# First batch of a graph-convolution kernel: the second operator's scaling, transposes and x products moved behind the fold of the norm

## The chip, the cores and the metric

The kernel runs on all 8 cores of one Trainium2 chip. Each core takes 16 of the 128 graphs; nothing is exchanged between cores. The metric is the device time in microseconds (us) of the slowest core.

## The reference

For each graph, with H = (adj != 0) and w the first row of adj:

```python
xw = jnp.einsum('ncd,hd->nch', x, W)
Dn = jnp.einsum('nce,ne->nc', H, w);  Dn = jnp.where(Dn > 0, 1.0 / Dn, 0.0)
Be = H.sum(axis=1);                   Be = jnp.where(Be > 0, 1.0 / Be, 0.0)
m = Be[:, :, None] * jnp.einsum('nce,nch->neh', H, xw)
out = Dn[:, :, None] * jnp.einsum('nce,neh->nch', H, m) + b
...
h = layer_norm(relu(hypergraph_conv(x, adj, W1, b1)), gamma, beta)
y = hypergraph_conv(h, adj, W2, b2) + x
x = layernorm(x + y)
```

x is 128 graphs of 128 nodes and 512 features, the hidden layer has 1024, adj is 128 x 128 per graph. Both convolutions of a graph use one operator G = D^-1 H B^-1 H^T.

## The kernel before

**Batches.** A core works through 4 batches (NB) of 4 graphs (GB). A batch has 512 columns, 128 nodes of each graph. Products run on TensorE as float32r, each factor split into a high and a low part (names ending in h and l), three products for one: high by high, low by high, high by low.

**A batch on TensorE.** First the hidden layer: 8 hidden tiles (HT) of 128 features, each 12 products into one of three banks p_main (`hidden`). Then the projection of each graph (`project`, graph i, 8 hidden tiles of 3 products each, 24 in all) into p_main or, for the last graph, p_stat. In between stand other pieces, placed by `between_terms` (named by graph and hidden tile) and by the body:

- the operator of the next batch: `operator` (H by beht_w into the banks p_prep and p_stat), the denominators (`scale_operator` on VectorE: dsafe, above, counts, dinv, drec, g_sums), the scaling into g_sb (two graphs on VectorE, two on ScalarE in `scale_last_graphs`), `transpose_operator` (four transposes into p_prep and p_stat), and `copy_gt` on ScalarE, which writes gt. `split_gt` makes gth (ScalarE) and gtl (VectorE) of gt for the current batch's aggregation;
- the x products of the next batch, `aggregate_x(b + 1, dt)`: 4 products of G^T by x per tile dt, float32, alternating between two banks p_at. ScalarE copies the high part (ath) and VectorE makes the low part (atl), both in `split_at`;
- the norm's statistics: ScalarE's relu leaves rh, rr and the squares rq, VectorE makes rl and adds up rr and rq in `sums`. After the last tile `sum_blocks` reduces them twice to block_sums, and the fold (`statistics`, one product of 128x32) spreads them over the partitions. VectorE's `first_norm` makes mean and variance (negmean1, var1) of them and GpSimd rstd1;
- the aggregation of each graph's result, `aggregate_y`: VectorE's `centre` writes centred, ScalarE scales it to yh, VectorE's `split_y` makes yl, then three products by gth and gtl go to the bank p_agg. There is one p_agg: the next graph's aggregation waits until VectorE's `add_residual` has read it (semaphore t_ready). `piece_statistics` (bn_stats), `graph_statistics` (bn_aggr) and `graph_variance` follow, then GpSimd and ScalarE finish the output (`last_norm`);
- the residual, 2x + b2 plus a beta term (`residual`, `add_beta_term`), on VectorE.

**The first batch** has more work: W1 and W2 are split on their way in, p_agg collects the column sums of W2 (`add_column_sums`, copied to cbb), and eight steps of `add_beta` collect W2 beta, which `weight_beta` multiplies by ones in p_prep; ScalarE copies it to wbb. Its schedule is in T_AT, FOLD_AT, BETA_AT and Y_AT. In each pair the first number is the graph, the second the hidden tile behind which the piece stands, both counted from 0.

**Order.** Every engine's order is written by hand, engine by engine; each has one queue and runs in order. A semaphore wait holds everything behind it on that engine.

## Time and profile before

| | us |
|---|---|
| median of 3 runs | 231.4 (231.36 to 231.74) |
| profiled execution, slowest core, first to last instruction | 229.6 |
| the other cores | 227.7 to 229.4 |
| TensorE busy | 219.1 |
| VectorE busy | 176.6 |
| ScalarE busy | 112.8 |
| GpSimd busy | 23.9 |

The profiled execution is one run of the program; its time is given as the span of its slowest core. Busy times of TensorE are of pipelined products, whose ends are modelled: the distance from one start to the next tells more than the duration. Every core shows the same waits in the first batch.

### The profile page before, as it was taken

To read this page: it belongs to the slowest core of one execution; us is meant where nothing else is said; L and a number is where in the kernel's file an instruction comes from. 1 tells how busy PE (TensorE), PEld (TensorE's weight loads), DVE (VectorE), ACT (ScalarE), POOL (GpSimd) and SP (SyncE) were. 2 spreads that over 40 slices of the span, in tenths; PEclk is the share of its full clock that TensorE was granted. 3 is DMA by queue.
4 is the path that set the end of the run, shared out by engine and by line. 5 is a ranking of instruction groups with operands and counts; after the bars stand their busy time and mean duration, and the time that the engine had idled before them with its cause. 6 is when DMAs were issued, how large, how long until landed. Compare 5 with 4: busy or idle time off the path is not lost.

```text
span 229.6 us, 3955 instructions; the slowest of 8 cores (227.7 to 229.6 us)
## 1 busy us (share of the span) xinstructions
PE 219.1 (95%) x1075; PEld 183.8 (80%) x1075; DVE 176.6 (77%) x409; ACT 112.8 (49%) x188; POOL 23.9 (10%) x41
## 2 busy tenths in 40 slices
PE   7999999999999999999999999999999999999960
PEld 7788888878877888888888888888888888888940
DVE  5569999896688799968667599948667588856971
ACT  3358989522232996703135796613135797302240
POOL 1000000001022220001012230001012130010220
PEclk9999999999999999999999999999999999999995
DMA  7999415000000009203200013000000012000023
GB/s 150 246 296 237 130 46 186 1 0 0 3 0 1 0 21 286 108 0 110 77 0 0 3 56 130 0 3 0 0 1 0 4 69 114 1 3 1 0 91 91
DMA packets 6501, 14.15 MB, mean 62 GB/s; under 512 B 592, under 2 KB 1104, under 8 KB 6096
## 3 DMA queue, kind: packets, MB, share of 16 engines
q1 hardware_dynamic: 5632, 12.60, 18.0%
q10 hardware_dynamic: 848, 1.31, 2.1%
q8 instruction: 9, 0.15, 0.3%
q14 instruction: 12, 0.10, 0.1%
HBM read 9.71 MB, written 4.19 MB: 61 GB/s over the span
## 4 chain that ended last, share of the span: by engine, by line
PE 74%; DVE 10%; issue 7%; ACT 4%; POOL 1%; DVEq 0%; POOLq 0%; ACTq 0%
PE p_main L353 9%; PE p_main L358 9%; PE p_main L354 9%; PE p_main L497 7%; PE p_main L499 7%; PE p_main L498 7%; PE p_at L345 7%; PE p_main L392 3%; PE p_stat L497 2%; PE p_stat L498 2%; PE p_stat L499 2%; PE p_agg L303 2%; PE p_agg L447 1%; PE p_agg L450 1%; PE p_agg L448 1%
## 5 line engine op out<-in xcount | busy, mean ns | idle before, releaser
L353 PE MATMUL p_main<-ath,w1h 128*128 128x512 f32 x120 | 47.0, 392 | 0.0
L358 PE MATMUL p_main<-atl,w1h 128*128 128x512 f32 x120 | 46.7, 389 | 0.0
L354 PE MATMUL p_main<-ath,w1l 128*128 128x512 f32 x120 | 46.7, 389 | 0.0
L497 PE MATMUL p_main<-w2h,rh 128*128 128x512 f32 x96 | 38.1, 397 | 0.0
L499 PE MATMUL p_main<-w2h,rl 128*128 128x512 f32 x96 | 37.5, 390 | 0.0
L498 PE MATMUL p_main<-w2l,rh 128*128 128x512 f32 x96 | 37.4, 390 | 0.0
L688 ACT ACTIVATE yh<-centred,small 128x512 fp32r<-128x512 f32 x15 | 10.9, 723 | 53.1 <-DVE centred L944 43.3
L1041 DVE TENSOR_TENSOR rl<-rr,rh 128x512 fp32r<-128x512 f32 x32 | 22.1, 689 | 8.2 <-ACT rr L605 8.2
L600 ACT ACTIVATE rh<-p_main,vectors_sb 128x512 fp32r<-128x512 f32 x32 | 21.8, 680 | 9.7 <-PE p_main L358 8.9
L358 PEld LDWEIGHTS p_main<-atl,w1h 128*128 128x128 f32 x120 | 22.5, 188 | 4.7
L354 PEld LDWEIGHTS p_main<-ath,w1l 128*128 128x128 f32 x120 | 22.5, 188 | 4.6
L353 PEld LDWEIGHTS p_main<-ath,w1h 128*128 128x128 f32 x120 | 22.5, 188 | 4.6
L605 ACT ACTIVATE rr<-p_main,vectors_sb 128x512 f32<-128x512 f32 x32 | 21.8, 681 | 0.0
L609 ACT ACTIVATE rq<-rr 128x512 f32<-128x512 f32 x32 | 20.2, 633 | 2.9
L499 PEld LDWEIGHTS p_main<-w2h,rl 128*128 128x128 f32 x96 | 18.0, 188 | 3.9
L498 PEld LDWEIGHTS p_main<-w2l,rh 128*128 128x128 f32 x96 | 18.1, 188 | 3.6
L497 PEld LDWEIGHTS p_main<-w2h,rh 128*128 128x128 f32 x96 | 18.0, 188 | 3.5
L581 ACT ACTIVATE ath<-p_at 128x512 fp32r<-128x512 f32 x16 | 9.4, 596 | 21.0 <-PE p_at L345 21.0
L975 DVE SCALAR_TENSOR_TENSOR yl<-centred,small,yh 128x512 fp32r<-128x512 f32 x15 | 11.3, 752 | 9.8 <-ACT yh L688 8.5
L1167 POOL TENSOR_TENSOR small<-small,neghalf 128x1 f32<-128x1 f32 x15 | 9.7, 649 | 80.7 <-DVE small L1008 80.7
L885 DVE TENSOR_TENSOR sums<-sums,rr 128x512 f32<-128x512 f32 x24 | 16.4, 683 | 0.0
L345 PE MATMUL p_at<-gt,x_sb 128*128 128x128 f32 x128 | 16.2, 278 | 0.0
(163 smaller groups left out, 357.9 us busy)
## 6 DMA issues: line engine op xcount, KB each, us to landing
x_sb<-x SPq DMA_DIRECT2D x3, 1024.0 KB, 6.5
out<-t_sb SPq DMA_DIRECT2D x3, 1024.0 KB, 4.6
x_sb<-x SPq DMA_DIRECT2D x4, 256.0 KB, 7.4
x_sb<-w2t SPq DMA_DIRECT2D x1, 1024.0 KB, 13.0
resid<-w1t SPq DMA_DIRECT2D x2, 512.0 KB, 14.6
t_sb<-w2t SPq DMA_DIRECT2D x1, 1024.0 KB, 9.8
adjt_sb<-adjt SPq DMA_DIRECT2D x3, 256.0 KB, 2.7
out<-t_sb SPq DMA_DIRECT2D x3, 256.0 KB, 3.8
```

The costliest lines, as they stand in the source:

```text
L345: last = pe.matmul(p_at[dt % 2][:, g * P:(g + 1) * P], x_ring[b % 2][:, dt, g], gt[:, g], start=True, stop=True)
L353: pe.matmul(p_main[ht % MAIN][:], w1h[:, dt, cols], ath[:, dt], start=dt == 0, stop=False)
L354: pe.matmul(p_main[ht % MAIN][:], w1l[:, dt, cols], ath[:, dt], start=False, stop=False)
L358: last = pe.matmul(p_main[ht % MAIN][:], w1h[:, dt, cols], atl[:, dt], start=False, stop=dt == DT - 1)
L497: pe.matmul(acc, rh[:, ht, rows], w2h[:, ht, piece.cols], start=ht == 0, stop=False)
L498: pe.matmul(acc, rh[:, ht, rows], w2l[:, ht, piece.cols], start=False, stop=False)
L499: last = pe.matmul(acc, rl[:, ht, rows], w2h[:, ht, piece.cols], start=False, stop=ht == HT - 1)
L600: act.activation(rh[:, ht], p_main[ht % MAIN][:], ACT.Relu, bias=bias).then_inc(rh_ready, 1)
L605: act.activation(rr[:, ht % RS], p_main[ht % MAIN][:], ACT.Relu, bias=bias).then_inc(r_ready, 1)
L609: act.activation(rq[:, ht % RS], rr[:, ht % RS], ACT.Square).then_inc(q_ready, 1)
L885: dve.tensor_tensor(sums[:, 0], sums[:, 0], rr[:, ht % RS], ALU.add).then_inc(sum_steps, 1)
L1041: dve.tensor_tensor(rl[:, ht], rr[:, ht % RS], rh[:, ht].bitcast(F32), ALU.subtract)\
```

## The change

It touches the first batch and, in one place each, the second operator's scaling on VectorE and ScalarE.

- TensorE: the transposes of the second operator move from behind the sixth hidden tile of the first graph to behind the seventh of the third. The fold keeps its place behind the fourth hidden tile of the second graph, goes to p_agg in place of p_prep and no longer waits for gt. The first two x products of the second batch move from behind the fold to the end of the third graph, the last two from there to the end of the fourth. The beta product goes to p_at[0] and one hidden tile later; the first graph's aggregation moves to behind the fourth graph's first hidden tile, the second's to behind its seventh.
- ScalarE: split_gt, scale_last_graphs and copy_gt move behind the last relu and the copy of cbb; all four graphs of the second operator are scaled there.
- VectorE: the first two residuals, split_gt and the denominators move behind the block sums. What follows in the first batch is written out in a new function, finish_first.
- From the third operator on, VectorE scales its two graphs next to each other behind drec.

```diff
-        T_AT, FOLD_AT, BETA_AT, Y_AT, EARLY_BETA = (0, 5), (1, 3), (2, 2), ((2, 5), (3, 3)), 3
+        T_AT, FOLD_AT, BETA_AT, Y_AT, EARLY_BETA = (2, 6), (1, 3), (2, 3), ((3, 0), (3, 6)), 3
...
-                    if not last_batch:
+                    if not first and not last_batch:
                         aggregate_x(b + 1, 0)
                         aggregate_x(b + 1, 1)
...
-                    if i == 2 and not last_batch:
+                    if i == 2 and first:
+                        pe.wait_ge(wbb_ready, 1)
+                        aggregate_x(b + 1, 0)
+                        aggregate_x(b + 1, 1)
+                    if i == (3 if first else 2) and not last_batch:
                         aggregate_x(b + 1, 2)
                         aggregate_x(b + 1, 3)
...
+                if b == 1:
+                    for g in range(HALF):
+                        last = act.activation(g_sb[:, g], s_and_d[0][:, g, :P], ACT.Copy, scale=drec[:, g:g + 1])
+                    last.then_inc(g_first_ready, 1)
...
                     act.activation(cbb[:], p_agg[:], ACT.Copy).then_inc(cbb_ready, 1)
-                    split_at(b + 1, 0)
-                    split_at(b + 1, 1)
+                    split_gt(b)
                     act.wait_ge(beta_steps, HT)
                     act.activation(sum_high, beta_sum, ACT.Copy).then_inc(sum_high_ready, 1)
+                    scale_last_graphs(b + 1)
                     act.wait_ge(w2beta_done, 1)
-                    act.activation(wbb[:], p_prep[:], ACT.Copy).then_inc(wbb_ready, 1)
+                    act.activation(wbb[:], p_at[0][:], ACT.Copy).then_inc(wbb_ready, 1)
+                    copy_gt(b + 1)
...
+            def finish_first(of_batch):
+                split_gt(0)
+                centre(0, of_batch[0])
+                centre(0, of_batch[1])
+                residual(0, 0)
+                residual(0, 1)
+                split_y(of_batch[0])
+                split_at(1, 0)
+                split_at(1, 1)
+                split_y(of_batch[1])
+                add_beta_term(0, 0)
+                residual(0, 2)
+                add_residual(0, of_batch[0])
+                piece_statistics(of_batch[0])
+                add_beta_term(0, 1)
+                graph_statistics(of_batch[0])
+                graph_variance(0, 0)
+                centre(0, of_batch[2])
+                residual(0, 3)
+                split_y(of_batch[2])
+                add_residual(0, of_batch[1])
+                piece_statistics(of_batch[1])
+                split_at(1, 2)
+                split_at(1, 3)
...
-                        if ht == 6:
-                            residual(b, 0)
...
-                    if ht == 3:
+                    if ht == 3 and not first:
                         split_gt(b)
-                    if ht == 5 and not last_batch:
+                    if ht == 5 and not first and not last_batch:
                         scale_operator(b + 1)
...
                     for ht in range(HT // 2, HT):
                         add_beta(ht)
-                        if ht == HT - 3:
-                            residual(b, 1)
+                    scale_operator(1)
                     split_sum()
-                else:
-                    residual(b, 2)
+                    first_norm(b)
+                    finish_first(of_batch)
+                    return
```

On TensorE, around the fold in the second graph of the first batch (L497 to L499 are the projection's three products, L425 the fold, L345 the x products), before:

```order
L499 MATMUL p_main<-w2h,rl 128x512
L425 MATMUL p_prep<-block_sums,fold 128x32
L345 MATMUL p_at<-gt,x_sb 128x128 x8
L497 MATMUL p_main<-w2h,rh 128x512
L498 MATMUL p_main<-w2l,rh 128x512
```

and there now (L499 to L501 are the projection, L427 the fold):

```order
L501 MATMUL p_main<-w2h,rl 128x512
L427 MATMUL p_agg<-block_sums,fold 128x32
L499 MATMUL p_main<-w2h,rh 128x512
L500 MATMUL p_main<-w2l,rh 128x512
L501 MATMUL p_main<-w2h,rl 128x512
```

The x products have left the fold's side, and the fold writes p_agg.

On TensorE, from the seventh hidden tile of the fourth graph to the second batch's first hidden product, now (L347 are x products, L449 to L452 the third graph's aggregation, L355 the hidden layer); before, L447 to L450 followed the last L499 directly, and no x products stood there:

```order
L501 MATMUL p_stat<-w2h,rl 128x512
L347 MATMUL p_at<-gt,x_sb 128x128 x8
L449 MATMUL p_agg<-yh,gth 128x512
L450 MATMUL p_agg<-yh,gtl 128x512
L452 MATMUL p_agg<-yl,gth 128x512
L355 MATMUL p_main<-ath,w1h 128x512
```

The last x products now stand ahead of the third aggregation, and the hidden layer that reads them stands behind it.

On VectorE, from the second graph's yl to the add of its residual, before (L975 split_y, L954 the beta term, L987 add_residual, L993 piece_statistics, L944 centre, L998 and L1008 graph statistics and variance):

```order
L975 SCALAR_TENSOR_TENSOR yl<-centred,small,yh 128x512
L954 SCALAR_TENSOR_TENSOR resid<-wbb,g_sums,resid 128x512
L987 TENSOR_TENSOR t_sb<-p_agg,resid 128x512
L993 BN_STATS bns<-t_sb 128x6
L944 SCALAR_TENSOR_TENSOR centred<-cbb,small,p_main 128x512
L998 BN_AGGR mean_var<-bns 128x2
L1008 TENSOR_SCALAR small<-mean_var 128x1
L975 SCALAR_TENSOR_TENSOR yl<-centred,small,yh 128x512
L987 TENSOR_TENSOR t_sb<-p_agg,resid 128x512
```

and now (L992, L971, L1004, L1010, L961, L1015, L1025 in the same order, L893 residual):

```order
L992 SCALAR_TENSOR_TENSOR yl<-centred,small,yh 128x512
L971 SCALAR_TENSOR_TENSOR resid<-wbb,g_sums,resid 128x512
L893 SCALAR_TENSOR_TENSOR resid<-x_sb,b2b 128x512
L1004 TENSOR_TENSOR t_sb<-p_agg,resid 128x512
L1010 BN_STATS bns<-t_sb 128x6
L971 SCALAR_TENSOR_TENSOR resid<-wbb,g_sums,resid 128x512
L1015 BN_AGGR mean_var<-bns 128x2
L1025 TENSOR_SCALAR small<-mean_var 128x1
L961 SCALAR_TENSOR_TENSOR centred<-cbb,small,p_main 128x512
L893 SCALAR_TENSOR_TENSOR resid<-x_sb,b2b 128x512
L992 SCALAR_TENSOR_TENSOR yl<-centred,small,yh 128x512
L1004 TENSOR_TENSOR t_sb<-p_agg,resid 128x512
```

A residual and a beta term have come in between the second graph's yl and the centring of the third.

## Rows read from the trace of the kernel before

**Rows 1.** The page's header, the slowest core's span.
```profile
span 229.6 us, 3955 instructions; the slowest of 8 cores (227.7 to 229.6 us)
```
**Rows 2.** Windows: stretch, length, busy us of PE, PEld, DVE, ACT, POOL; PEclk; DMA.
```profile
49.00:52.00 3.00, 2.65 (x20) 2.55 (x21) 2.82 (x5) 0.74 (x2) 0.00 (x0) 1.00 0.00 0
```
**Rows 3.** Timeline, TensorE, 43 to 52: start, duration (us), engine, line, what.
```profile
43.13 0.40 PE L405 MATMUL p_agg<-w2l,ones_r 128*128 128x512 f32 x1
...
44.03 0.39 PE L498 MATMUL p_main<-w2l,rh 128*128 128x512 f32 x1
...
48.61 0.39 PE L499 MATMUL p_main<-w2h,rl 128*128 128x512 f32 x1
49.32 0.38 PE L425 MATMUL p_prep<-block_sums,fold 128*128 128x32 f32 x2 [0.32 <-DVE block_sums L910]
...
51.83 0.39 PE L498 MATMUL p_main<-w2l,rh 128*128 128x512 f32 x1
```
**Rows 4.** Timeline, TensorE, around the fold of the last batch.
```profile
202.81 0.39 PE L499 MATMUL p_main<-w2h,rl 128*128 128x512 f32 x1
...
203.49 0.40 PE L498 MATMUL p_main<-w2l,rh 128*128 128x512 f32 x1
```
**Rows 5.** Timeline, TensorE, 60 to 70: the later x products, then the batch's end.
```profile
60.80 0.39 PE L499 MATMUL p_main<-w2h,rl 128*128 128x512 f32 x1
...
63.04 0.40 PE L498 MATMUL p_stat<-w2l,rh 128*128 128x512 f32 x1
...
68.78 0.39 PE L499 MATMUL p_stat<-w2h,rl 128*128 128x512 f32 x1
69.28 0.47 PE L447 MATMUL p_agg<-yh,gth 128*128 128x512 f32 x1
69.59 0.39 PE L448 MATMUL p_agg<-yh,gtl 128*128 128x512 f32 x1
```
**Rows 6.** Timeline, ScalarE, 39 to 69: scaling, last relu, gt copy, ath, yh.
```profile
39.09 0.63 ACT L560 ACTIVATE g_sb<-p_stat,small 128x128 f32<-128x128 f32 x2 [0.36 <-DVE small L818]
...
41.40 0.69 ACT L605 ACTIVATE rr<-p_main,vectors_sb 128x512 f32<-128x512 f32 x1
...
44.12 0.38 ACT L569 ACTIVATE gt<-p_stat 128x256 f32<-128x256 f32 x1
...
51.85 0.60 ACT L581 ACTIVATE ath<-p_at 128x512 fp32r<-128x512 f32 x1 [0.29 <-PE p_at L345]
...
66.78 0.72 ACT L688 ACTIVATE yh<-centred,small 128x512 fp32r<-128x512 f32 x1 [3.66 <-DVE centred L944]
67.41 1.07 ACT L581 ACTIVATE ath<-p_at 128x512 fp32r<-128x512 f32 x2
```
**Rows 7.** Timeline, VectorE, last rl of the first batch and second block sum.
```profile
42.20 0.69 DVE L1041 TENSOR_TENSOR rl<-rr,rh 128x512 fp32r<-128x512 f32 x1 [0.41 <-ACT rr L605]
...
48.46 0.71 DVE L910 TRANSPOSE_TENSOR_REDUCE block_sums<-sums 128x16 f32<-128x512 f32 x1
```
**Rows 8.** Timeline, VectorE, 63 to 69, every row.
```profile
63.89 0.75 DVE L954 SCALAR_TENSOR_TENSOR resid<-wbb,g_sums,resid 128x512 f32<-128x512 f32 x1
64.56 0.68 DVE L987 TENSOR_TENSOR t_sb<-p_agg,resid 128x512 f32<-128x512 f32 x1
65.34 0.69 DVE L993 BATCH_NORM_STATS2 bns<-t_sb 128x6 f32<-128x512 f32 x1
65.95 0.73 DVE L944 SCALAR_TENSOR_TENSOR centred<-cbb,small,p_main 128x512 f32<-128x512 f32 x1
66.60 0.18 DVE L998 BATCH_NORM_AGGREGATE mean_var<-bns 128x2 f32<-128x6 f32 x1
66.88 0.15 DVE L1008 TENSOR_SCALAR small<-mean_var 128x1 f32<-128x1 f32 x1
67.67 0.75 DVE L975 SCALAR_TENSOR_TENSOR yl<-centred,small,yh 128x512 fp32r<-128x512 f32 x1 [0.64 <-ACT yh L688]
68.34 0.68 DVE L987 TENSOR_TENSOR t_sb<-p_agg,resid 128x512 f32<-128x512 f32 x1
```

More of the change, by code:

```diff
@@ L409, in weight_beta @@
             def weight_beta():
-                pe.wait_ge(var1_steps, 1)
                 pe.wait_ge(sum_high_ready, 1)
-                pe.matmul(p_prep[:], ones_r[:], sum_high, start=True, stop=False)
+                pe.matmul(p_at[0][:], ones_r[:], sum_high, start=True, stop=False)
                 pe.wait_ge(sum_low_ready, 1)
-                pe.matmul(p_prep[:], ones_r[:], sum_low, start=False, stop=True).then_inc(w2beta_done, 1)
+                pe.matmul(p_at[0][:], ones_r[:], sum_low, start=False, stop=True).then_inc(w2beta_done, 1)
             def statistics(b, last_batch):
-                if not last_batch:
+                if b == 0:
+                    pe.wait_ge(cbb_ready, 1)
+                    pe.wait_ge(fold_steps, BLOCKS)
+                elif not last_batch:
                     pe.wait_ge(gt_ready, 2 * b + 3)
-                if b == 0:
-                    pe.wait_ge(fold_steps, BLOCKS)
                 pe.wait_ge(block_sums_ready, 2 * b + 2)
-                pe.matmul(p_fold, fold[:], block_sums[:].rearrange("p i c -> p (i c)"), start=True, stop=True)\
+                pe.matmul(p_fold if b > 0 else first_fold, fold[:], block_sums[:].rearrange("p i c -> p (i c)"), start=True, stop=True)\
                   .then_inc(stats_done, 1)
@@ L466, in between_terms @@
                     statistics(b, last_batch)
-                    if not last_batch:
+                    if not first and not last_batch:
                         aggregate_x(b + 1, 0)
@@ L642, in body @@
                         last_norm(b - 1, GB - 2)
-                    if ht == 2:
+                    if ht == 2 and not first:
                         split_gt(b)
@@ L648, in body @@
                         scale_edges(b + 1)
-                    if ht == 6 and not last_batch:
+                    if ht == 6 and not first and not last_batch:
                         scale_last_graphs(b + 1)
@@ L655, in body @@
                             split_w2(of_w2)
-                if not last_batch:
+                if not first and not last_batch:
                     copy_gt(b + 1)
@@ L680, in body @@
                         split_at(b + 1, 1)
+                    if i == 3 and first:
+                        split_at(b + 1, 2)
+                        split_at(b + 1, 3)
                     if not piece.halved:
@@ L689, in body @@
                                        scale=rstd1[:, piece.g:piece.g + 1]).then_inc(yh_ready, 1)
-                    if i == 2 and not last_batch:
+                    if i == 0 and first:
+                        split_at(b + 1, 0)
+                        split_at(b + 1, 1)
+                    if i == 2 and not first and not last_batch:
                         split_at(b + 1, 2)
@@ L811, in scale_operator @@
                     dve.reciprocal(dinv[:, graphs], dsafe[:, graphs]).then_inc(d_steps, 1)
-                if b > 0:
-                    dve.wait_ge(gt_done, 2 * b)
-                dve.wait_ge(d_steps, n + 4)
-                dve.tensor_scalar(g_sb[:, 0], s_and_d[0][:, 0, :P], dinv[:, 0:1], above[:, 0:1], ALU.mult, ALU.mult)
                 dve.wait_ge(d_steps, n + 8)
                 dve.tensor_tensor(drec, dinv, above, ALU.mult).then_inc(d_steps, 1)
-                dve.tensor_scalar(g_sb[:, 1], s_and_d[0][:, 1, :P], dinv[:, 1:2], above[:, 1:2], ALU.mult, ALU.mult)\
-                   .then_inc(g_first_ready, 1)
+                if b > 1:
+                    dve.wait_ge(gt_done, 2 * b)
+                    for g in range(HALF):
+                        last = dve.tensor_scalar(g_sb[:, g], s_and_d[0][:, g, :P], dinv[:, g:g + 1], above[:, g:g + 1],
+                                                 ALU.mult, ALU.mult)
+                    last.then_inc(g_first_ready, 1)
                 dve.wait_ge(d_steps, n + DREC_STEPS)
@@ L1035, in _ @@
             residual_after = (3, 4)
+            def finish_first(of_batch):
[22 more added lines that the diff above has]
+                split_at(1, 3)
+                add_beta_term(0, 2)
+                centre(0, of_batch[3])
+                graph_statistics(of_batch[1])
+                graph_variance(0, 1)
+                split_y(of_batch[3])
+                add_residual(0, of_batch[2])
+                piece_statistics(of_batch[2])
+                add_beta_term(0, 3)
+                graph_statistics(of_batch[2])
+                graph_variance(0, 2)
             def body(b, first, last_batch):
@@ L1077, in body @@
                         add_beta(ht)
-                        if ht == HT - 3:
-                            residual(b, 1)
+                    scale_operator(1)
                     split_sum()
-                else:
-                    residual(b, 2)
+                    first_norm(b)
+                    finish_first(of_batch)
+                    return
+                residual(b, 2)
                 first_norm(b)
                 centre(b, of_batch[0])
-                if not first:
-                    residual(b, 3)
+                residual(b, 3)
                 for i, piece in enumerate(of_batch[:GB - 1] if last_batch else of_batch):
@@ L1096, in body @@
                         split_at(b + 1, 1)
-                    if first and i == 0:
-                        residual(b, 2)
                     if not last_batch and i < 2:
@@ L1103, in body @@
                         add_beta_term(b, 2 * i + 1)
-                    if first and i == 0:
-                        residual(b, 3)
                     if last_batch and i == 1:
```

4 lines of the change are left out of this document (3 added, 1 removed).

## The prediction

> **What bounds the kernel now.** I read the page's header first, then the busy time by stretch, then TensorE's timeline through the first batch, and only then the two engines that feed it. The slowest core spans 229.6 us [rows 1], and TensorE's timeline shows products back to back nearly from end to end. Its float32r products of 512 columns start about 0.229 us apart: from the row at 44.03 to the row at 48.61 lie 20 steps, 4.58 us [rows 3]. So nothing that VectorE, ScalarE or GpSimd does costs time unless TensorE stands still for it. The clock is at its upper level, 1.00 granted, even in the stretch with TensorE's largest gap in the first batch, where it is busy 2.65 of 3.00 us [rows 2], so no edit here can win or lose time by the clock. All that a reordering of the first batch can win is its gaps, and TensorE has two behind its start-up:
> - the fold. The last product before it starts at 48.61, the fold not until 49.32, and its wait is for VectorE's block sums; normal speed is reached again with the second product behind the x products, at 51.83 [rows 3]. The stretch lasts 3.22 us.
> - the end of the batch. The last product of the fourth graph starts at 68.78, the first of the third graph's aggregation at 69.28 and the second at 69.59 [rows 5]: 0.81 us where two steps take 0.46, so 0.35 us is lost.
>
> **The change part by part.**
>
> The fold. It now stands alone between products, and half of the x products stand alone behind the third graph. What each costs without a wait can be read. In the last batch the fold stands alone: 202.81 to 203.49 is two steps and the fold, 0.68 us less two of 0.23, so the fold costs 0.22 [rows 4]. The x products of two tiles alone: 60.80 to 63.04 less 0.46 is 1.78 [rows 5]. Before, both together cost 3.22 - 0.46 = 2.76. After: 0.22 + 1.78 = 2.00. The gain is 0.76 if the fold finds its sums ready. I take off 0.03 for one more place at which products run a little slow behind float32 ones: **0.73 us**.
> The page "TensorE: Matmul & The Clock Gate" of the Trainium skill, section "Back-to-back issue gap", gives about 60 cycles, some 25 ns, for a matmul of up to 64 columns. By it the two passes of the fold would be an estimated 0.05 us and the gain 0.17 larger. The row above has 0.22 for it, and the row is what the sum uses.
>
> Are the sums ready? The last step in front of them that VectorE waits for is ScalarE's last relu, which ends at 41.40 + 0.69 = 42.09; VectorE starts the matching rl at 42.20 and the second block sum starts at 48.46 and ends at 49.17, with nothing but its own queue between [rows 6, 7]. The change takes split_gt (one copy; absorbed later by ScalarE's own wait) and scale_last_graphs from ScalarE's queue ahead of that relu. The latter stands at 39.09 with 0.63 busy and 0.36 of waiting ahead of it [rows 6]: without it the queue behind runs 1.0 us earlier. VectorE loses two residuals, split_gt and scale_operator there, so it is in front of the relu and does not hold it. Sums: 49.17 - 1.0 = 48.15. TensorE comes earlier too, since the four transposes (43.13 to 44.03 less 0.46, 0.44 us [rows 3]) now stand behind: it wants the fold's weights when its last product starts, at 48.61 - 0.44 = 48.17. The sums' signal takes another 0.1 (the row at 49.32 behind 49.17). So the fold is about 0.1 late: I charge **0.1**, between 0 and 0.3, the upper end if the relu moves by only 0.8.
>
> The transposes cost the same 0.44 at their new place. Their scaling on ScalarE (four of 128x128, about 1.2 us by the pair of 0.63) and VectorE's small operations follow the block sums and have until the third graph's seventh hidden tile, some 7 us later: hidden. What is new is that x products stand only three products behind the transposes. The second gt copy on ScalarE started at 44.12 and ended at 44.50, 1.14 after the transposes' start at about 43.36, one step behind 43.13 [rows 3, 6]; the x products start 0.44 + 0.68 = 1.12 behind it and need the first half at once, the second two graphs later. Cost **0.05**, between 0 and 0.15. Wbb is copied well before, and the first graph's yh, now behind the gt copies in ScalarE's queue, is wanted only one hidden tile into the fourth graph, some 2 us later.
>
> The end of the batch. The third graph's aggregation now stands behind the last x products, so the old loss of 0.35 is covered, if its inputs come. They come later, since the first and second aggregation moved into the fourth graph, and p_agg is one buffer: the third waits until VectorE has added the residual to the second. That chain I count from A, the start of ScalarE's copy of the second new x tile, which comes 0.02 behind the second product that follows those x products (51.85 and 51.83 [rows 3, 6]).
> TensorE from there: 29 products (2 + 3 + 18 + 3 + 3) of 0.229 are 6.64, and x products 1.78: it wants the aggregation at A + 8.42.
> The feeding chain, by the steps from row to row: ath to yh 0.50 (two ath take 1.07); yh 0.72; to yl 0.17 (66.78 + 0.72 to 67.67); yl to beta term 0.67; beta term to residual 0.67; residual to add_residual 0.61; to piece_statistics 0.78; to the second beta term 0.61; to bn_aggr 0.65; to the variance 0.28; to centre 0.10, less than its 0.15; centre 0.75; yh again 0.10 + 0.72; to yl 0.17; yl to add_residual 0.67; its 0.68; and 0.26 from there to TensorE (68.34 + 0.68 to 69.28) [rows 5, 6, 8]. Sum 9.11. Where the pair does not stand in the rows I took that of the same lengths: 0.67 behind an operation of 0.75, 0.61 behind one of 0.68.
> The wait is 9.11 - 8.42 = 0.69, and 0.08 for the first step behind it (69.28 to 69.59 is 0.31, not 0.23): **0.77 us**. This is a new wait of twice the old one at the same instruction. Bounds: below, 0.4, if each of the 18 handovers is 0.02 shorter; above, 1.1, if 0.02 longer.
>
> Nothing else waits. The lows of the last x tiles are made right behind that add, at A + 10.8 at the latest, and are wanted at A + 11.7. The fourth aggregation, behind the second hidden tile of the next batch, is wanted at about A + 17.0, with its add done at A + 16.5. From then on all queues stand where they stood, a little earlier, with TensorE busy throughout; a shift of the first batch arrives at the end whole. x_sb is held longer by the late residuals, but SP issues the next load into it long after in both; no DMA is moved.
>
> **Sum**: gain 0.73 + 0.35 = 1.08; loss 0.1 + 0.05 + 0.77 = 0.92; net gain 0.16, some 0.2 us. The profiled execution spans 229.6, the runs' median is 231.4, so 1.8 us lie outside first to last instruction and the edit touches none of it. 231.4 - 0.2 = **231.2 us**.
>
> **The rivals.**
> - The new wait is small (**faster**). If VectorE's chain is 0.4 shorter or more, or the slow pace behind transposes is less, the gain grows to 0.5 and up to 1.08 - 0.15 = 0.93: 230.5 to 230.9. For it: my chain has 18 handovers and each was taken from a neighbouring pair; the two sides of the subtraction are near 9 us and their difference below 1. Against: the chain's longest parts are plain durations. Chance 0.27.
> - The fold's sums do not come earlier (**no change, other cause**). If ScalarE's last relu moves by 0.5 only, the fold waits 0.5 more and the gain is gone: 231.5 to 231.7. Against: the wait and the copies taken out are in the rows [rows 6]. Chance 0.10, with the same sign as the forecast's band.
> - VectorE runs without overlap in the new order (**slower**). In the rows each VectorE operation starts 0.08 before the end of the one ahead (63.89 + 0.75 against 64.56 [rows 8]). If in the new neighbourhood the next one starts only at the end, the nine VectorE steps of the chain grow by 0.7, the wait at the third aggregation is 1.45, and the kernel takes 231.9. From a wait of 0.95 the gain is gone; from 1.4 the kernel is measurably slower. The page "VectorE: DVE Perf Modes", section "The DRAIN you can't avoid", of the Trainium skill says that the next operation does not start until the pipe is empty, which would give this; the overlapping rows speak against it. Any other lengthening of that chain by 0.7 gives the same. Chance 0.11.
> - The change doesn't do what it says: if the fold were still bound to the transposes, a wait of microseconds would stand at 48. The order above shows the fold with its own bank and no such wait, so under 0.01.
>
> **How the numbers follow.** A measurement of this kernel can tell some 0.2%, 0.46 us, from no change. The forecast has 0.51, its own range 230.9 to 231.6, and gives "same"; the fold rival adds 0.10 there. Faster takes 0.27, slower 0.12. The range 230.5 to 231.8 leaves out the far end of the slower rival and what is better than a gain of 0.9.
>
> **What would show it.** Right: the fold starts within 0.3 us of the last product before it; the third aggregation starts 0.6 to 0.9 late, waiting for VectorE's add; its second product starts 0.1 to 0.4 before the 69.59 of before, and TensorE has no new gap later. Wrong: a fold wait of over 0.3, a gap ahead of the x products, or an aggregation that starts on time.

## Result and the profile after

The changed kernel takes 230.67 us, median of 18 runs, against 231.25 for the kernel before, measured beside it: ratio 0.9970, 95% interval 0.9961 to 0.9979, so 0.7 us (0.5 to 0.9) faster; the two medians alone are 0.58 us apart, inside that interval. The prediction said 231.2 against 231.4, a gain of 0.2 us, which it called "same" because it took 0.2%, 0.46 us, as the least that can be told from no change. The measured 0.3% is small but, by that yardstick, a gain. The time lies in the predicted range of 230.5 to 231.8; it misses the range of the likeliest case, 230.9 to 231.6, by 0.2 us.

To see where the time went, two stretches of TensorE's timeline are enough. The **first stretch** runs from the first projection product of the first batch to the first hidden product of the second; the **last stretch** from the last batch's first hidden product to the last product of all. Here are their ends in the kernel before (core 6), TensorE's timeline: start, duration, engine, line, what.
```profile
36.55 0.39 PE L497 MATMUL p_main<-w2h,rh 128*128 128x512 f32 x1
...
70.05 0.40 PE L353 MATMUL p_main<-ath,w1h 128*128 128x512 f32 x1
...
173.11 0.39 PE L353 MATMUL p_main<-ath,w1h 128*128 128x512 f32 x1
...
221.96 0.67 PE L442 MATMUL p_stat<-ys_last,gt 128*128 128x256 f32 x2 [0.99 <-ACT ys_last L672]
```
And in the changed kernel (core 5, the slowest; header of the page, then the same view):
```profile
span 229.5 us, 3951 instructions; the slowest of 8 cores (226.9 to 229.5 us)
```
```profile
37.15 0.39 PE L499 MATMUL p_main<-w2h,rh 128*128 128x512 f32 x1
...
70.27 0.39 PE L355 MATMUL p_main<-ath,w1h 128*128 128x512 f32 x1
...
173.30 0.39 PE L355 MATMUL p_main<-ath,w1h 128*128 128x512 f32 x1
...
221.81 0.67 PE L444 MATMUL p_stat<-ys_last,gt 128*128 128x256 f32 x2 [0.87 <-ACT ys_last L683]
```
First stretch, from the first row to the second: 33.50 before, 33.12 after, a gain of 0.38. Last stretch, from the third row to the fourth: 48.85 before, 48.51 after, a gain of 0.34 in a batch that the diff does not seem to touch. Hidden product to hidden product of the batches in between stays at 51.5 twice. The sum, 0.72, is the 0.7 measured. The spans (229.6 and 229.5) do not show it: what follows the last product took 6.0 to 7.7 us from core to core in both kernels. On nearly all cores the first stretch repeats within 0.1 us and the last within 0.03, so they, not the spans, are the yardstick below.

The fold, which answers to [rows 3]:
```profile
48.71 0.39 PE L501 MATMUL p_main<-w2h,rl 128*128 128x512 f32 x1
48.94 0.32 PE L427 MATMUL p_agg<-block_sums,fold 128*128 128x32 f32 x2
49.09 0.48 PE L499 MATMUL p_main<-w2h,rh 128*128 128x512 f32 x1
49.40 0.40 PE L500 MATMUL p_main<-w2l,rh 128*128 128x512 f32 x1
```
It no longer waits: from 48.71 to 49.40 it is 0.69, and less two steps of 0.23 that leaves 0.23 for the fold. The transposes and the first half of the x products:
```profile
56.93 0.39 PE L501 MATMUL p_main<-w2h,rl 128*128 128x512 f32 x1
57.16 0.38 PE L333 MATMUL p_prep<-ident,g_sb 128*128 128x128 f32 x2
57.38 0.38 PE L333 MATMUL p_stat<-ident,g_sb 128*128 128x128 f32 x2
57.52 0.47 PE L499 MATMUL p_main<-w2h,rh 128*128 128x512 f32 x1
57.83 0.39 PE L500 MATMUL p_main<-w2l,rh 128*128 128x512 f32 x1
58.05 0.40 PE L501 MATMUL p_main<-w2h,rl 128*128 128x512 f32 x1
58.29 1.95 PE L347 MATMUL p_at<-gt,x_sb 128*128 128x128 f32 x16
59.99 0.47 PE L499 MATMUL p_stat<-w2h,rh 128*128 128x512 f32 x1
60.30 0.39 PE L500 MATMUL p_stat<-w2l,rh 128*128 128x512 f32 x1
```
No wait for the gt copy; 56.93 to 57.83 less 0.46 is 0.44, and 58.05 to 60.30 less 0.46 is 1.79. The end of the batch, which answers to [rows 5]:
```profile
66.69 0.39 PE L501 MATMUL p_stat<-w2h,rl 128*128 128x512 f32 x1
66.92 1.95 PE L347 MATMUL p_at<-gt,x_sb 128*128 128x128 f32 x16
69.50 0.47 PE L449 MATMUL p_agg<-yh,gth 128*128 128x512 f32 x1 [0.64 <-DVE t_sb L1004]
69.81 0.40 PE L450 MATMUL p_agg<-yh,gtl 128*128 128x512 f32 x1
```
Undisturbed, x products are followed 1.70 later (58.29 to 59.99). Here it is 2.58, so the new wait costs 0.88 us.

### The profile page after: what moved, and what is told of

Same layout as the page of the kernel before. It is cut to its first block, busy times and chain, and to the rows that moved or that the text cites. A ratio compares the mean times of both kernels' runs of the same rounds, so it can differ in the third digit from the quotient of the medians.

```text
span 229.5 us, 3951 instructions; the slowest of 8 cores (226.9 to 229.5 us)
## 1 busy us (share of the span) xinstructions
PE 218.9 (95%) x1075; PEld 184.7 (80%) x1075; DVE 176.3 (77%) x407; ACT 113.0 (49%) x190; POOL 24.3 (11%) x41
## 4 chain that ended last, share of the span: by engine, by line
PE 87%; DVE 5%; issue 4%; ACT 1%; POOL 0%; DVEq 0%; POOLq 0%; ACTq 0%
PE p_main L360 12%; PE p_main L356 12%; PE p_main L355 12%; PE p_main L499 9%; PE p_main L501 9%; PE p_main L500 9%; PE p_at L347 6%; PE p_main L394 3%; PE p_agg L305 2%; PE p_stat L500 2%; PE p_stat L499 2%; PE p_stat L501 2%; DVE t_sb L1004 1%; PE p_agg L449 1%; PE p_agg L452 1%
## 5 line engine op out<-in xcount | busy, mean ns | idle before, releaser
L355 PE MATMUL p_main<-ath,w1h 128*128 128x512 f32 x120 | 47.0, 391 | 0.0
L499 PE MATMUL p_main<-w2h,rh 128*128 128x512 f32 x96 | 38.1, 396 | 0.0
L501 PE MATMUL p_main<-w2h,rl 128*128 128x512 f32 x96 | 37.5, 390 | 0.0
L355 PEld LDWEIGHTS p_main<-ath,w1h 128*128 128x128 f32 x120 | 22.5, 188 | 4.6
L501 PEld LDWEIGHTS p_main<-w2h,rl 128*128 128x128 f32 x96 | 18.0, 188 | 3.9
L499 PEld LDWEIGHTS p_main<-w2h,rh 128*128 128x128 f32 x96 | 18.0, 188 | 3.5
L992 DVE SCALAR_TENSOR_TENSOR yl<-centred,small,yh 128x512 fp32r<-128x512 f32 x15 | 11.3, 752 | 7.7 <-ACT yh L702 6.7
L1227 POOL TENSOR_TENSOR small<-small,neghalf 128x4 f32<-128x4 f32 x4 | 4.4, 1109 | 114.3 <-DVE small L948 114.3
```

What stands on the lines that cost most here:

```text
L355: pe.matmul(p_main[ht % MAIN][:], w1h[:, dt, cols], ath[:, dt], start=dt == 0, stop=False)
L499: pe.matmul(acc, rh[:, ht, rows], w2h[:, ht, piece.cols], start=ht == 0, stop=False)
L501: last = pe.matmul(acc, rl[:, ht, rows], w2h[:, ht, piece.cols], start=False, stop=ht == HT - 1)
```

## Experiments

One table with the stretches of all runs (typical core of each) comes after the runs. "Ratio" is always to the kernel before, with its 95% interval. Line numbers of an edited kernel can stand a line or two off.

**1. The new wait taken away.** The third aggregation of the first batch goes to another bank:
```diff
-agg_acc = p_main[HT % MAIN] if b == NB - 1 and g == 1 else p_agg
+agg_acc = p_main[HT % MAIN] if b == NB - 1 and g == 1 else p_prep if b == 0 and g == 2 else p_agg
...
+                        if b == 1:
+                            pe.wait_ge(t_ready, 3)
                         operator(b + 1)
```


> The changed kernel with the third graph's aggregation of the first batch put into p_prep, so that TensorE no longer waits for add_residual of the second graph. My theory: that wait is worth what the changed kernel's trace shows there, 3.12 between the first x product's successor and the aggregation less the work in between, 0.88 us, and a shift of the first batch reaches the end whole: first projection product to the second batch's first hidden product 33.05 to 33.13 becomes 32.2 to 32.3, time 0.85 us below the changed kernel, about 229.8 (0.994 of the kernel before). Rival A: the next thing is late as well (yl of the third graph or the fourth graph's add), half of it or less comes: 230.2 to 230.5. Rival B: slack later in the program takes it up and the time stays at 230.7.


Measured: ratio 0.9972 (0.9956 to 0.9989), 231.02 against 231.49. First stretch 32.23, as expected; but the second batch (from its first hidden product to that of the third) grew from 51.53 to 51.95. TensorE's next aggregation still waited for the add of the third (t_ready of 3), which that graph's own bank makes needless. Rival A was right that less than the whole would come, so the edit was mended (run 6).

**2 and 3. The place on VectorE.** What was late in the last stretch is one VectorE instruction. Before (core 6), VectorE's timeline:
```profile
209.28 0.74 DVE L944 SCALAR_TENSOR_TENSOR centred<-cbb,small,p_main 128x512 f32<-128x512 f32 x1
211.36 0.75 DVE L975 SCALAR_TENSOR_TENSOR yl<-centred,small,yh 128x512 fp32r<-128x512 f32 x1 [1.34 <-PE p_agg L450]
```
After (core 5):
```profile
209.47 0.74 DVE L961 SCALAR_TENSOR_TENSOR centred<-cbb,small,p_main 128x512 f32<-128x512 f32 x1
211.21 0.75 DVE L992 SCALAR_TENSOR_TENSOR yl<-centred,small,yh 128x512 fp32r<-128x512 f32 x1 [0.99 <-PE p_agg L452]
```
The idle time ahead of yl is 1.34 before and 0.99 after, though the releasing product of TensorE starts 1.28 us behind centre in both (210.56 and 210.75). From yl on, the two kernels run alike: the VectorE operation at 218.32 before and 218.16 after stands 6.96 and 6.95 behind it, and the last product waits for ScalarE's ys_last in both. The change leaves six instructions fewer on VectorE ahead of yl, waits counted. The edit of runs 2 and 3, once on the changed kernel and once on the kernel before:
```diff
+                if last_batch:
+                    for _ in range(6):
+                        dve.wait_ge(ones_ready, 1)
                 for ht in range(HT):
```


> The changed kernel with six more wait instructions on VectorE at the start of the last batch, each on a semaphore that has long been reached. The changed kernel has six instructions fewer on VectorE than the kernel before, so this puts the last batch's instructions at the same places in VectorE's stream as before. Theory (place): the kernel before loses 0.34 us in the last batch because one VectorE instruction (yl of the second graph) starts 0.41 instead of 0.07 us after what it waits for, and that comes from where the instruction stands in the stream; here the late start is back, last batch's first hidden product to last TensorE instruction 48.85 instead of 48.50, time +0.35, about 231.0. Rival (order): the reordered scaling of the later batches, which this kernel keeps, removed it: 48.50 stays, time 230.7.

> The kernel before with the same six wait instructions on VectorE at the start of the last batch. Theory (place): the late start falls on another instruction, and the last batch's first hidden product to last TensorE instruction comes to 48.50 where that one has slack (48.85 where it has not); time 230.9 against 231.25. Rival (order): nothing moves, 48.85 and 231.25, as the scaling of the later batches is in its old order. In the first batch nothing changes by either: 33.42 to 33.51.


Measured: last stretch 48.85 in the changed kernel with six waits, 48.50 in the kernel before with six waits, on all eight cores of each. Ratios 1.0007 (0.9989 to 1.0025) and 0.9985 (0.9975 to 0.9996). The changed kernel with them, core 6:
```profile
211.86 0.75 DVE L992 SCALAR_TENSOR_TENSOR yl<-centred,small,yh 128x512 fp32r<-128x512 f32 x1 [1.34 <-PE p_agg L452]
```
Six empty waits add the loss to one kernel and remove it from the other. So the number of instructions ahead decides; the order of the scaling does not.

**4. ScalarE delayed by a microsecond.**
```diff
+                    if ht == 6 and first:
+                        act.activation(centred[:], rr[:, 1:3], ACT.Copy)
```


> The changed kernel with one copy of 1024 columns (about 1.0 us, writes a buffer that is overwritten before it is read) on ScalarE ahead of the last two w2h of the first batch, where the kernel before had the two g_sb (0.63) and 0.36 us of waiting. Theory: the norm's fold is on time in the changed kernel only because ScalarE's last relu comes a microsecond earlier; with the copy rr is back at 41.9, the block sums come 0.9 to 1.0 us later, at 49.7, TensorE waits 0.75 us ahead of the fold, first projection product to second hidden 33.8, time about 231.4. Rival: the fold is on time because VectorE is free of the operator's scaling: then VectorE takes up the delay and the fold waits 0.2 us or less, time 230.7 to 230.9.


Measured: ratio 0.9999 (0.9983 to 1.0015). On three of the cores 0 to 3 the first stretch is 34.05, core 3 has 34.67; the fold waits again (core 0):
```profile
49.20 0.38 PE L427 MATMUL p_agg<-block_sums,fold 128*128 128x32 f32 x2 [0.70 <-DVE block_sums L929]
```
It stands 12.65 behind the first projection product instead of 11.79, 0.86 late. So ScalarE's queue up to the last relu sets the fold there. On cores 4 to 7 the same kernel has 33.1 and no wait. What differs is the granted clock of TensorE. 1.00 is its upper level, 2.4 GHz; the 0.81 below lies between that and the lower level, 1.2 GHz. Windows of the kernel of run 3, core 0 (stretch, length, busy us of PE, PEld, DVE, ACT, POOL; PEclk; DMA):
```profile
20.00:24.00 4.00, 4.00 (x19) 3.29 (x19) 4.00 (x6) 3.82 (x7) 0.00 (x0) 1.00 0.91 201
24.00:28.00 4.00, 4.00 (x20) 3.30 (x19) 3.79 (x6) 3.91 (x7) 0.00 (x0) 1.00 0.18 65
```
and core 5:
```profile
20.00:24.00 4.00, 4.00 (x18) 3.33 (x17) 4.00 (x6) 3.82 (x7) 0.00 (x0) 0.88 0.75 161
24.00:28.00 4.00, 4.00 (x17) 3.34 (x16) 3.79 (x7) 3.91 (x7) 0.00 (x0) 0.81 0.38 143
```
TensorE had been busy without a break on both cores, 4.00 of 4.00 us from 16 to 20 as well. In all four profiles of runs 1 to 4 cores 4 to 7 reach the first projection product 18.0 to 18.5 us behind the first product of `hidden`, the others 17.2 to 17.6. ScalarE and VectorE are as busy on either core and do not slow down, so their sums are in time. The kernel before with six waits has a first stretch of 33.46 on cores 0 to 3 and 32.75 to 32.83 on 4 to 7, the changed one with six waits 33.1 on both. On a die with that dip the change's first batch is 0.35 us slower, not faster.

Core 3's 34.67 has another source. ScalarE waits there 1.74 us for the transfer of W2 (x_sb<-w2t) at 18.81 us. Core 4 of the changed kernel's first profile and two cores of its repeat (run 5) show the same: waits of 1.26, 2.29 and 1.75, and a fold 0.41 to 0.55 late, all at a granted clock of 1.00. No other core of any profile waits more than 0.81 there, and of the changed kernel's cores no other has a late fold. The row of the first profile, core 4:
```profile
18.49 1.34 ACT L605 ACTIVATE w2h<-x_sb,vectors_sb 128x512 fp32r<-128x512 f32 x2 [1.26 <-DMA x_sb<-w2t]
```
So in the changed kernel nothing is left between ScalarE's queue and the fold.

**5 to 8.** The changed kernel again; the mended edit (`pe.wait_ge(t_ready, 2)` for the fourth piece); that same pair of edits on the kernel before; and the first residual put back on VectorE ahead of the block sums:
```diff
-                residual(0, 0)
                 residual(0, 1)
...
+                    if ht == 6 and first:
+                        residual(b, 0)
```


> The changed kernel once more, unchanged, beside the next three on their chip. In the runs of the earlier call the four cores of one die showed a granted clock of 0.81 to 0.93 between 20 and 32 us and reached the first projection 1.1 us later relative to the first hidden product; there the kernel before no longer waited for the fold (first projection to second hidden 32.75, not 33.46). Theory: the first batch's gain of 0.37 exists only on cores without that dip; on a die with it the changed kernel stands at 33.1 against 32.75 of before. If this chip shows the dip on the die of the slowest core: ratio 0.998 to 1.000; without it 0.997. Rival: the gain does not depend on the clock and the ratio is 0.997 in either case.

> The changed kernel with the third graph's aggregation of the first batch in p_prep, as before, and the fourth graph's aggregation, which goes to p_agg, waiting for the second graph's add alone instead of the third's. With the wait for the third's add the earlier kernel gave 0.41 of its 0.88 us back in the second batch, where that aggregation stood at 6.07 instead of 5.67 us after the first hidden product. Theory: that is gone now, stretches 32.23, 51.53, 51.51, 48.50 in the four batches, 0.88 below the changed kernel, ratio to the changed kernel 0.996, to before 0.993 to 0.995. Rival: the second batch keeps its 51.95 because TensorE's early start meets another late step (yl of the fourth graph): ratio to the changed kernel 0.998.

> The kernel before with the same two edits to its aggregations. Theory: its third aggregation waits 0.355 us in the trace of before, so first projection to second hidden goes from 33.46 to 33.1 (to 32.4 on cores with the clock dip), and the rest stays (51.53, 51.51, 48.85): 0.35 us below before, ratio 0.9985. Together with the place of the instructions on VectorE this would account for all that the change is worth, and the move of the work behind the fold would be worth only what it frees at the fold. Rival: there is another wait right behind it and the ratio is 1.000.

> The changed kernel with the residual of the first graph put back on VectorE behind the seventh hidden tile of the first batch, where the kernel before had it. It is 0.69 us on VectorE ahead of the block sums. Theory (ScalarE's last relu sets the block sums; VectorE idles 1.01 us ahead of the last rl): most of it falls into that idle time, the fold comes 0.1 us later or less, 33.1 stays for first projection to second hidden. Rival (VectorE's own load sets them): the block sums come 0.69 later and the fold waits about 0.5, 33.6; the later residual's place is free then, so the third aggregation may get 0.69 back, 32.9 to 33.1, which is told apart by the fold's own start, 11.79 after the first projection product against 12.3.


Measured: ratio 0.9969 (0.9955 to 0.9982) for the changed kernel. No profile of runs 5 to 8 has the dip, so the changed kernel itself was not timed under it.
The mended edit: ratio 0.9951 (0.9934 to 0.9967), 230.20 us. The aggregation is on time, yet the second batch keeps its 51.95: the transposes wait now (core 5):
```profile
94.49 0.41 PE L333 MATMUL p_prep<-ident,g_sb 128*128 128x128 f32 x2 [0.26 <-DVE g_sb L837]
```
VectorE's g_sb stands at 93.61, 56.51 behind the first projection product; in the changed kernel it is 93.67 - 37.15 = 56.52. VectorE did not move at all: it runs without a gap there and is a second bound, 0.4 us behind TensorE. The rival had the size right, but the late step is g_sb, not the yl that it named.
The kernel before with the pair: 0.9989 (0.9977 to 1.0001), first stretch 33.12, second batch 51.60, so it keeps 0.29 of its 0.36.
The residual put back: 0.9992 (0.9979 to 1.0004), first stretch 33.45, fold at 12.08. That is between my theory and its rival, and the trace shows why (core 0): the last rl, which waits for ScalarE's last relu, is where it was, 4.59 behind the first projection product (4.60 in the changed kernel), but
```profile
47.45 0.65 DVE L911 TENSOR_TENSOR sums<-sums,rq 128x512 f32<-128x512 f32 x1
48.57 0.71 DVE L927 TRANSPOSE_TENSOR_REDUCE block_sums<-sums 128x16 f32<-128x512 f32 x1 [0.47 <-DVE sums L911]
```
the block sum starts 0.47 behind its input, where 0.11 is normal. It looks like the late start of runs 2 and 3; 11 and 12 test that.

**9 and 10. VectorE relieved in the second batch.** Both edits of run 6, and the second residual of that batch moved behind the operator's scaling; beside it the move alone:
```diff
-                    if ht in residual_after and not first:
-                        residual(b, residual_after.index(ht))
+                    moved = 3, 6 if b == 1 else 4
+                    if ht in moved and not first:
+                        residual(b, moved.index(ht))
```


> The changed kernel with both edits to the first batch's aggregations, and with the second batch's second residual (0.68 us on VectorE) moved from behind the fifth hidden tile to behind the seventh, behind the operator's scaling. With the edits to the aggregations alone the transposes of the second batch waited 0.42 us for g_sb: VectorE ran without a gap from 84 to 96 us and its g_sb came at the same time as in the changed kernel. Theory (VectorE is the second bound there): g_sb comes 0.6 earlier, the second batch is back at 51.53, first projection to second hidden 32.23, last batch 48.50: 0.88 below the changed kernel, ratio to before 0.993. Rival: VectorE's backlog only moves to the block sums, which the fold of the second batch waits for: 51.75 to 51.95, ratio 0.995.

> The changed kernel with that residual's move alone. Theory: in the changed kernel the transposes of the second batch do not wait for g_sb, so nothing changes: 33.1, 51.53, 51.51, 48.50, ratio to before 0.997. Rival: if VectorE's load in the second batch bounds the changed kernel as well, the second batch falls below 51.5.


Measured: 0.9929 (0.9911 to 0.9947), 229.86 us, with 32.2, 51.53, 51.51 and 48.50; the move alone 0.9966 (0.9954 to 0.9979) and no stretch changed. This is the fastest kernel of the study, 1.6 us below the kernel before. The end of its first batch (core 1):
```profile
67.05 1.95 PE L347 MATMUL p_at<-gt,x_sb 128*128 128x128 f32 x16
68.75 0.48 PE L449 MATMUL p_prep<-yh,gth 128*128 128x512 f32 x1
69.07 0.40 PE L450 MATMUL p_prep<-yh,gtl 128*128 128x512 f32 x1
```
The aggregation starts 1.70 behind the x products: no wait is left.

**11 and 12. Place or load.** Empty waits ahead of the last rl of the first batch, eight on the changed kernel and four on the one with the residual put back (run 8):
```diff
                 for ht in range(HT):
+                    if first and ht == HT - 1:
+                        for _ in range(8):
+                            dve.wait_ge(ones_ready, 1)
```


> The changed kernel with eight more wait instructions on VectorE, each on a semaphore reached long before, ahead of the last rl of the first batch, where VectorE stands idle for 1.01 us. Background: with the residual put back ahead of the block sums the fold came 0.30 us later, though the last rl did not move; the trace has the second block sum 0.47 instead of 0.11 after its input, at place 180 of VectorE's instructions (its waits counted). The late start of the last batch stands at place 813, and another at 433 on the second batch's centre. Theory (place): at place 180 whatever is due there starts 0.35 late, so here the second block sum, now at 180 with no residual ahead of it, starts late as well: fold 12.1 after the first projection product instead of 11.79, first projection to second hidden 33.45, time +0.3. In the last batch yl now stands at 815, past 813, whose wait precedes it: 48.50, or 48.85 if the late start reaches two places on. Rival (load): the residual's 0.69 us made the fold late and eight waits alone do nothing: 11.79 to 11.9, 33.1.

> The changed kernel with the first residual back ahead of the block sums and four such waits ahead of the last rl, so that the second block sum stands at place 184 and not 180. Theory (place): its late start is gone or falls on a step ahead of it, where VectorE runs without waiting, so the fold is back at 11.8 to 11.9 after the first projection product, and first projection to second hidden at 33.1 to 33.2, with the residual still ahead of the sums. Rival (load): the fold stays at 12.08 or comes later, 33.45 or more. In the last batch yl stands at 811: 48.50 if only place 813 itself is late, 48.85 if the places just ahead are too.


Measured: eight waits and no residual: the first stretch 33.44, ratio 0.9986 (0.9973 to 0.9999). The residual and four waits: 33.10 on all cores, fold at 11.79, ratio 0.9967 (0.9952 to 0.9982). The last stretch is 48.50 in both. VectorE's second block sum, first with eight waits and no residual (core 1):
```profile
47.08 0.65 DVE L911 TENSOR_TENSOR sums<-sums,rq 128x512 f32<-128x512 f32 x1
48.19 0.71 DVE L927 TRANSPOSE_TENSOR_REDUCE block_sums<-sums 128x16 f32<-128x512 f32 x1 [0.46 <-DVE sums L911]
```
then with the residual and four waits (core 1):
```profile
47.16 0.65 DVE L911 TENSOR_TENSOR sums<-sums,rq 128x512 f32<-128x512 f32 x1
47.91 0.71 DVE L927 TRANSPOSE_TENSOR_REDUCE block_sums<-sums 128x16 f32<-128x512 f32 x1
```
So the residual's 0.69 us of load costs nothing, and the late start is a matter of place. The wait counted (0.11 or 0.47) is from the end of the first row to the start of the second.

The stretches beside the measured ratios (all in us; dip: cores 4 to 7 in runs 1 to 4):

| kernel | first stretch | second batch | last stretch | ratio |
|---|---|---|---|---|
| before | 33.48, dip 32.8 | 51.53 | 48.85 | 1 |
| changed, twice | 33.11 | 51.53 | 48.50 | 0.9970, 0.9969 |
| 1 other bank | 32.23 | 51.95 | 48.50 | 0.9972 |
| 2 changed, six waits | 33.11 | 51.53 | 48.85 | 1.0007 |
| 3 before, six waits | 33.46, dip 32.8 | 51.53 | 48.50 | 0.9985 |
| 4 ScalarE delayed | 34.05, dip 33.1 | 51.53 | 48.50 | 0.9999 |
| 6 other bank, mended | 32.23 | 51.95 | 48.50 | 0.9951 |
| 7 before, other bank | 33.12 | 51.60 | 48.85 | 0.9989 |
| 8 residual back | 33.45 | 51.53 | 48.50 | 0.9992 |
| 9 as 6, second residual later | 32.21 | 51.53 | 48.50 | 0.9929 |
| 10 second residual later | 33.10 | 51.53 | 48.50 | 0.9966 |
| 11 eight waits | 33.44 | 51.53 | 48.50 | 0.9986 |
| 12 residual back, four waits | 33.10 | 51.53 | 48.50 | 0.9967 |

Outside runs 1 to 4 the differences of the stretches give each ratio to within 0.001. Run 9: 1.27 + 0.35 = 1.62 us, or 0.993; run 6: 1.25 - 0.42 + 0.35 = 1.18, or 0.995. In runs 1 and 2 only the values of the dip fit: run 1 gains 0.57 - 0.42 + 0.35 = 0.50 us, or 0.998, and run 2 loses 33.1 - 32.8 = 0.3, or 1.001. Without the dip they would be 0.995 and 0.998, outside both intervals. So the dip reaches the total; the slowest core of these two kernels was one of 4 to 7 in 10 of 11 executions each.

## Why the prediction was right and wrong, step by step

- **Fold.** Sized at 0.73 from the rows of before; the rows give 2.76 - (0.23 + 1.79) = 0.74. Right.
- **Are the sums ready.** I charged 0.1 (with a slip: 49.17 less 1.0 is 48.17, not 48.15, which changes nothing); the fold waits 0, but for the three cores on which W2 came late (0.4 to 0.6). The reason given, that ScalarE's last relu decides and VectorE stands ahead of it, is shown by runs 4 and 12: a delay of 1.0 there brings 0.86 of wait, and 0.69 us more on VectorE brings none. I had not seen that the gain exists only while TensorE keeps its clock in the hidden stage. Where that fell to 0.81, the fold of the kernel before stands 12.27 instead of 12.75 behind the first projection product, so it had hardly a wait to lose.
- **Gt copies.** Charged 0.05, measured 0.
- **The third aggregation.** Forecast 0.77, measured 0.88, at the instruction and for the add that were named. VectorE's chain from A (60.33) to 69.50 is 9.17 against my 9.11. Two errors in it partly cancel: the second yl came at A + 1.32, right behind the atl ahead of it, not at 1.39, and the centre starts 0.24 behind the variance (65.92, 66.16), not 0.10. The rest is that TensorE was 0.13 earlier than A + 8.42, less the 0.08 that I had added for the slow step. Run 7 confirms the 0.35 of before (0.36 gained), run 9 the 0.88.
- **Small waits.** Two, of 0.06 and 0.03, behind the first two aggregations of the kernel before went away as well; I had left them out. With the 0.74, less (0.88 - 0.35), that makes 0.30 of the 0.38; 0.08 stays unassigned, spread over some 130 products.
- **"From then on all queues stand where they stood."** This is the step that failed, and with it the size of the gain. The last stretch is 0.34 shorter, as much as the first, because six fewer instructions on VectorE moved its yl off a late place (runs 2 and 3). With the 0.38 of the first batch, where 0.16 was forecast, it makes the measured 0.7. The order listing had shown two operations fewer on VectorE, and I read them as time only, not as a shift of all that stands behind.
- **"A shift of the first batch arrives at the end whole."** It held for the 0.38. It is no law: of the 0.88 in run 6 only 0.46 arrived, until VectorE in the second batch was relieved as well.
- **Rivals.** The new wait was not small, it was larger than forecast. So the measured 230.67, inside that rival's 230.5 to 230.9, came by another road, and that it lies in the whole range at all is luck. Sums that do not come earlier: no. VectorE without overlap: no; yl at 61.65 lasts 0.75 and the next operation starts at 62.32, 0.08 ahead of its end.
```profile
61.65 0.75 DVE L992 SCALAR_TENSOR_TENSOR yl<-centred,small,yh 128x512 fp32r<-128x512 f32 x1
62.32 0.74 DVE L971 SCALAR_TENSOR_TENSOR resid<-wbb,g_sums,resid 128x512 f32<-128x512 f32 x1
```
By the Trainium skill, page "VectorE: DVE Perf Modes", section "The DRAIN you can't avoid", the next operation does not start until the pipe of the one ahead is empty, except that one which is not held starts earlier. In the rows the recorded spans overlap by 0.08, so the sum rightly went by the steps of the rows.
The other rule weighed, on the page "TensorE: Matmul & The Clock Gate" of the Trainium skill, section "Back-to-back issue gap", gives about 60 cycles for a matmul of up to 64 columns, which would have made the fold's two passes an estimated 0.05 us. The trace does not agree: between products of 512 columns the fold cost 0.23.

## What to carry to other kernels

An order change on a bound engine is worth the waits it removes less the waits it makes; here the one bank that all aggregations share took 0.88 us back, and the gain from a second bank came through whole only when VectorE, close behind TensorE in the next batch, was relieved too (229.86 us). Before a gain of some 0.3 us is credited to an edit, compare the stretches that it does not touch, and repeat the kernel with a few empty waits on the same engine: that alone moved this kernel by 0.35 us. A wait of one engine for two others depends on their relative pace, so read it on every core, with its granted clock.

## What the hardware did that I had not expected

**Late starts by place.** A VectorE instruction at certain places of its stream starts some 0.35 us late. Counted in the program's list of VectorE's instructions, waits included, I saw it at 180 (the block sum of runs 8 and 11), at 813 (the yl of before and of run 2) and at 433, the centre of the changed kernel's second batch, which starts 0.67 behind its input at no cost to TensorE (core 5):
```profile
103.42 0.16 DVE L948 SCALAR_TENSOR_TENSOR small<-small 128x4 f32<-128x4 f32 x1
104.26 0.75 DVE L961 SCALAR_TENSOR_TENSOR centred<-cbb,small,p_main 128x512 f32<-128x512 f32 x1 [0.67 <-DVE small L948]
```
Runs 11 and 12 push that centre to 441 and 437, and it is on time again, 0.32 behind its input. What now stands at 432 is late instead, 0.46 where 0.11 is normal (run 11, core 1):
```profile
103.44 0.16 DVE L944 TENSOR_TENSOR small<-small 128x4 f32<-128x4 f32 x1 [0.46 <-DVE small L942]
```
With the yl at 807, 811, 815 or 819, and the block sum at 172 or 184, neither is late.

The waits are rows of their own in the trace. With them and the accumulator reads counted, from 0, row 443 of VectorE comes 0.39 to 0.43 us behind the row ahead on all 8 cores in all 14 profiles, where the like rows beside it come 0.07 or 0.20 behind. What stands there differs: the last wait ahead of the centre in the changed kernel, an earlier wait in the kernel before, the small operation above in run 11. Row 827 is late by as much in the kernel before and in runs 2 and 7, where it is the second of the two waits ahead of yl, and in run 12, where yl is already running and nothing is lost. Row 187 is late in runs 8 and 11, and in the kernel before too (0.50), where the rl ahead of it is still running and the w2l behind it starts on time. So the late row costs time only where VectorE has nothing else in hand. The three rows lie 256 and 384 apart, twice and three times 128; row 571, another 128 on from 443, is not late in the changed kernel (0.07), so the spacing is no rule yet. The loading of instructions is a candidate, and the page of the profile lists queues for it (`q14 instruction: 12, 0.10, 0.1%` of the changed kernel), but no run ties one of its transfers to a late row, so the cause stays open.

**A clock dip on one die.** In windows of 4 us the granted clock of cores 4 to 7 was 0.85 to 1.00, then 0.81 to 0.83, then 0.92 to 0.98 between 20 and 32 us, and TensorE lost 0.8 to 1.2 us. In the kernel before (run 3) 0.7 of it came back at the fold's wait; in the changed kernel, which has no such wait, nothing came back. What brought the dip on no run shows: the four kernels with it ran side by side on one chip, runs 5 to 12 without it on three others.
